# Four mergers in a two-layer block: gate turned by channel, squares on ScalarE, experts scattered back by block, and wide unread products in three waits of TensorE

## The diff under test

Gate: the squares of the branches move from GpSimd to ScalarE, between its copies. The hidden layer's rows start ahead of the statistics. Logits are made with channels as rows (four products of 128x512 for a group of four tiles), copied by ScalarE and turned by eight narrow products for each half. VectorE does all the mixing. The second half's hidden layer no longer waits for the first half's gates.

Experts: rows carry a 129th column, the token's number. The first layer is made turned, with the weights (copied by VectorE to a fixed place) as the stationary side, so nothing is turned afterwards. Each slot is scattered by token as soon as it is done (23 indirect DMAs), and four plain loads bring the tokens back.

Layer 1: its set-up of weights stands ahead of the expert slots; gain and shift of the fourth norm are folded into the weights, and that norm is joined with the third; transposes, value projections and the first query and key projection follow each group of tiles, in the same block.

Wide products: `keep_busy` puts products of 128x512 that nobody reads into three waits of TensorE: four in layer 0's attention, three ahead of the loop of layer 1, four after its first turn of the maxima.

```diff
+        def keep_busy(bank, wide, n):
+            for _ in range(n):
+                nc.tensor.matmul(PS[:, bank, :], ident, wide, start=True, stop=True)
...
-                    nc.gpsimd.tensor_tensor(SQUARES[3], VTK[:, :, :], VTK[:, :, :], ALU.mult).then_inc(a2_squared, 1)
...
+                        if key == ("fir", 7):
+                            F.wait_taken(act, key)
+                            for s, src in ((3, VTK), (1, LTK)):
+                                nc.scalar.activation(SQUARES[s], src[:, :, :], ACT.Square).then_inc(a2_squared, 1)
...
-                                    last = nc.tensor.matmul(PS[:, 4, at:at + 4],
-                                                            GH[:, g % 2 * NH + h, t * P:(t + 1) * P],
-                                                            GW[:, 0, h * 4:h * 4 + 4], start=True, stop=True)
...
+                    def logits(g):
+                        F.wait_empty(pe, ("lc", g))
+                        for h in range(NH):
+                            F.wait_taken(pe, ("hid", g, h))
+                            last = nc.tensor.matmul(PS[DK * h:DK * h + DK, 4, :], GW[:, h, :], GH[:, g % 2 * NH + h, :],
+                                                    start=True, stop=True)
+                        last.then_inc(a3_full, 1)
...
+                                last = nc.tensor.matmul(
+                                    PS[:, 7, at:at + 16].rearrange("p (h s) -> p h s", h=NH), LC[:, g % 2, t * P:(t + 1) * P],
+                                    ident.rearrange("p (h c) -> p h c", h=NH)[:, :, 0:4], start=True, stop=True)
...
-                        for s, src in enumerate((STK, LTK)):
+                        for s, src in enumerate((STK, LTK, DEL, VTK)):
...
+                            if p == 0:
+                                keep_busy(at, pb("w1")[:, 0:512], 4)
                                 pe.wait_ge(b_ones, 1)
...
-            NORMS = 4
+            NORMS = 3
...
-                    pool.wait_ge(moe_stored, 16 * len(GROUPS))
-                    for t in range(NT):
+                    for j in range(SLOTS):
+                        if j % 4 == 0:
+                            pool.wait_ge(m_slots, j // 4 + 1)
+                        F.wait_taken(pool, ("down", j))
                         nc.gpsimd.indirect_dma_start(
-                            MO[:, t, :], None, expert_out,
-                            bass.IndirectOffsetOnAxis(ap=PLACE[:, t:t + 1], axis=0)).then_inc(moe_back[t // 4], 16)
+                            by_token, bass.IndirectOffsetOnAxis(ap=SLOT_TO[:, j:j + 1], axis=0), EO[:, j, 0:D],
+                            None).then_inc(moe_stored, 16)
...
+                    sp.wait_ge(moe_stored, 16 * SLOTS)
+                    for g in range(NG):
+                        own = slice(4 * g, 4 * g + 4)
+                        sp.dma_start(MO[:, own, :], by_token[0:NT * P, :].rearrange("(t p) c -> p t c", p=P)[:, own, :])\
+                            .then_inc(moe_back[g], 16)
...
-                            last = nc.tensor.matmul(bank, XBT[:, j * P:(j + 1) * P],
-                                                    pb("w1")[:, bass.ds(expert[j] * DF, DF)], start=True, stop=True)
-                        elif kind == "turn":
+                            pe.wait_ge(m_w1, j + 1)
+                            for c in range(4):
+                                last = nc.tensor.matmul(bank[:, c * P:(c + 1) * P], W1C[:, j % 2, c * P:(c + 1) * P],
+                                                        XBT[:, j * P:(j + 1) * P], start=True, stop=True)
...
+                    pe.wait_ge(c_ready, 2)
+                    for g in range(NG):
+                        pe.wait_ge(m_applied, applied[2, g])
+                        for t in range(4):
+                            last = nc.tensor.transpose(PS[:, g, t * P:(t + 1) * P], NRM[:, 4 * g + t, :], ident)
+                        last.then_inc(c_turned, 1)
+                        pe.wait_ge(c_copied, g + 1)
+                        for t in range(4):
+                            last = nc.tensor.matmul(PS[:, 4 + g, t * (64 + H2):(t + 1) * (64 + H2)],
+                                                    TR[:, (4 * g + t) * P:(4 * g + t + 1) * P], WVE[:, :], start=True,
+                                                    stop=True)
+                        last.then_inc(c_proj, 1)
+                        if g == 0:
+                            project(PS[:, 0, :], 0).then_inc(c_qk0, 1)
...
+                        if isinstance(p, int) and p == 0:
+                            keep_busy(UM.bank(0), pc("wq"), 4)
...
                     UM.open_full(pe)
+                    keep_busy(UM.bank(0), pc("wq"), 3)
```

More of the change, by code:

```diff
@@ new lines, in logits_turned @@
+                    def logits_turned(x):
+                        F.wait_empty(pe, ("lt", x))
+                        for g in (2 * x, 2 * x + 1):
+                            F.wait_taken(pe, ("lc", g))
+                            for t in range(4):
+                                at = (g % 2 * 4 + t) * 16
+                                last = nc.tensor.matmul(
+                                    PS[:, 7, at:at + 16].rearrange("p (h s) -> p h s", h=NH), LC[:, g % 2, t * P:(t + 1) * P],
+                                    ident.rearrange("p (h c) -> p h c", h=NH)[:, :, 0:4], start=True, stop=True)
+                        last.then_inc(a3_full, 1)
@@ L962, in _ @@
+                    hidden_rows(0)
+                    pe.wait_ge(stat_root, 1)
+                    pe.wait_ge(sf_zero, 1)
+                    stats_turned(0)
+                    stats_turned(1)
+                    hidden_stats(0)
+                    hidden_rows(1)
+                    hidden_stats(1)
                     pe.wait_ge(a3_ready, 1)
                     identity_part(0)
[L964 to L988, removed]
-                                    last = nc.tensor.matmul(PS[:, 4, at:at + 4],
-                                                            GH[:, g % 2 * NH + h, t * P:(t + 1) * P],
-                                                            GW[:, 0, h * 4:h * 4 + 4], start=True, stop=True)
-                        last.then_inc(a3_full, 1)
@@ L993, in _ @@
+                    pe.wait_ge(a3_ready, 2)
+                    logits(0)
+                    pe.wait_ge(stat_root, 2)
+                    stats_turned(2)
+                    logits(1)
+                    stats_turned(3)
+                    logits_turned(0)
+                    hidden_rows(2)
+                    hidden_stats(2)
+                    hidden_rows(3)
+                    hidden_stats(3)
+                    logits(2)
                     identity_part(1)
+                    logits(3)
@@ L1085, in gate_ask @@
                     def gate_ask(x):
[L1086 to L1091, removed]
+                        F.wait_full(dve, ("lt", x))
+                        nc.vector.tensor_tensor(LG[:, :, :], PS[:, 7, 0:128].rearrange("p (t c) -> p t c", t=HALF),
+                                                rows(GB[:, :], HALF), ALU.add).then_inc(a3_dve, 1)
+                        F.wait_taken(dve, ("lt", x))
                         V.link(nc.vector.tensor_reduce(SM[:, 0, :], quad, AX.X, ALU.max))
@@ L1223, in build, with project, take_projections @@
         OB = sbuf(ctx, "OB", [P, NT, D])
+        OC = sbuf(ctx, "OC", [P, NT, D])
+        s4 = ctx.enter_context(ExitStack())
+        VXT = sbuf(s4, "VXT", [P, NT, VX])
+        CT = sbuf(s4, "CT", [P, NT, H2])
+        BS = sbuf(s4, "BS", [P, 5])
+        QT = sbuf(s4, "QT", [P, 4])
+        WQK = sbuf(s4, "WQK", [P, 2 * P])
+        SEL = sbufr(s4, "SEL", [P, H2])
+        Q = [sbuf(s4, f"Q{n}", [P, L]) for n in range(2)]
+        KZ = [sbuf(s4, f"KZ{n}", [P, 4, L]) for n in range(2)]
+        d_weights = sem("d_weights")
+        def project(bank, b):
+            for n in range(2):
+                last = nc.tensor.matmul(bank[:, n * L:(n + 1) * L], WQK[:, n * P:(n + 1) * P], TR[:, bass.ds(b * L, L)],
+                                        start=True, stop=True)
+            return last
+        def take_projections(bank, odd):
+            nc.scalar.activation(Q[odd][:, :], bank[:, 0:L], ACT.Identity, bias=BS[:, 4:5], scale=1.0 / math.sqrt(HD2))
+            for s_ in range(4):
+                last = nc.scalar.activation(KZ[odd][:, s_, :], bank[:, L:2 * L], ACT.Identity, bias=BS[:, s_:s_ + 1],
+                                            scale=QT[:, s_:s_ + 1])
+            return last
         sb = ExitStack()
@@ L1326, in _ @@
                     pool.wait_ge(b_gain, 1)
-                    nc.gpsimd.tensor_tensor(of_half(NRM, 0), of_half(NRM, 0), rows(pb("be1"), 8), ALU.add)\
+                    nc.gpsimd.tensor_tensor(of_half(YB, 0)[:, :, 0:D], of_half(NRM, 0), rows(pb("be1"), 8), ALU.add)\
                         .then_inc(b_affine, 1)
@@ L1599, in _ @@
                                 dve.wait_ge(b_affine, 1)
```

(135 more changed lines are left out.)

404 lines of the change are left out of this document (174 added, 230 removed).

## The computation

```python
# layer 0: gate of four branches, per token and head
stats = concat([_stats(t) for t in (local_short, local_long, delta_out, v_direct)])
logits = gelu(concat([hs, stats]) @ gW1 + gb1) @ gW2 + gb2
probs = softmax(logits / exp(log_temp)) * (1 - sum(floor)) + floor
o = probs[0]*local_short + probs[1]*local_long + probs[2]*delta_out + probs[3]*v_direct
...
# layer 0: 4-head attention with layer norms, then one of 8 experts per token
idx = argmax(xf @ Wg.T)
for e in range(E):
    m = (idx == e)[:, None]
    h = relu(xf @ W1[e] + b1[e])
    out = out + m * (h @ W2[e] + b2[e])
# layer 1: layer norm with gain and shift, then projections, 16 heads, softmax, values
```

## The kernel as it stood

| what | value |
|---|---|
| time, median of 3 runs (lowest, highest) | 1067.34 us (1062.24, 1077.14) |
| time of the profiled execution | 1077.39 us |
| its span | 1074.6 us |
| TensorE, products | 786.2 us busy, 73% |
| VectorE | 616.3 us, 57% |
| ScalarE | 439.7 us, 41% |
| GpSimd | 101.9 us, 9% |
| granted clock of TensorE, mean | 0.779 |
| gate of layer 0 | about 248 to 340 us of the span |
| attention of layer 0's feed-forward part, and sort | 340 to 478 us |
| 23 slots of experts | 478 to 544 us |
| return of the tokens, norms, set-up of layer 1 | 544 to 637 us |
| loop of layer 1's attention | 637 to about 885 us |

### One profiled run, no edit

The page is one execution under the profiler, slowest core; times in us unless marked ns, Lnnn a source line. Parts: engine busy times, 40 slices in busy tenths (PEclk is TensorE's granted clock), DMA queues, the critical chain, the costliest instruction groups (busy, mean ns, idle before and its releaser), DMA issues. The chain is left out here.

```text
span 1074.6 us, 15713 instructions
## 1 busy us (share of the span) xinstructions
PE 786.2 (73%) x5869; PEld 648.3 (60%) x5869; DVE 616.3 (57%) x1343; ACT 439.7 (41%) x916; POOL 101.9 (9%) x93
## 2 busy tenths in 40 slices
PE   3975869498942786529910288999999994748986
PEld 2435869496642586416710277888888884536765
DVE  4129999963465264403338533277777736467484
ACT  3334335143423464204425402255555551445554
POOL 0011106100210101040050020000000000100000
PEclk9996667597865777559965555599999997768989
DMA  6100410005001000020010200000000000000000
GB/s 168 19 0 2 90 46 2 1 2 231 1 0 60 0 2 1 5 90 21 20 49 8 111 1 1 1 2 2 1 0 1 2 1 1 0 1 1 1 20 20
DMA packets 28159, 26.39 MB, mean 25 GB/s; under 512 B 17344, under 2 KB 26304, under 8 KB 27328
## 3 DMA queue, kind: packets, MB, share of 16 engines
q1 hardware_dynamic: 27072, 23.43, 7.1%
q0 software_dynamic: 1024, 2.10, 0.7%
HBM read 20.31 MB, written 5.21 MB: 24 GB/s over the span
## 5 line engine op out<-in xcount | busy, mean ns | idle before, releaser
L2093 PEld LDWEIGHTS PS<-VXT,PT 128*128 128x128 f32 x1024 | 129.4, 205 | 17.3 <-issue 13.3
L2093 PE MATMUL PS<-VXT,PT 128*128 128x73 f32 (+1 forms) x1024 | 136.7, 290 | 4.0 <-ACT PT L2116 4.0
L2203 DVE TENSOR_REDUCE MX<-PS 128x2 f32<-128x512 f32 x128 | 81.6, 686 | 64.0 <-PE PS L2058 63.5
L2116 ACT ACTIVATE PT<-PS 128x512 f32<-128x512 f32 x128 | 68.6, 597 | 54.2 <-PE PS L2063 54.2
L2055 PE MATMUL PS<-Q,KZ 32*128 32x256 f32 x512 | 84.8, 430 | 1.9 <-ACT KZ L1866 1.9
L2058 PE MATMUL PS<-KZ,Q 32*128 32x256 f32 x512 | 82.2, 464 | 4.9 <-DVEq L116 3.1
L2063 PE MATMUL PS<-MR,SEL 32*128 32x256 f32 x256 | 63.8, 501 | 0.0
L2058 PEld LDWEIGHTS PS<-KZ,Q 32*128 32x128 f32 x512 | 51.0, 218 | 8.4 <-DVE MX L2203 3.9
L2129 ACT ACTIVATE UB<-PS 128x292 f32<-128x292 f32 x64 | 26.6, 415 | 62.9 <-PE PS L2093 62.9
L1889 PE MATMUL PS<-BD,PC 128*128 128x16 f32 x8 | 1.9, 377 | 66.3 <-DVE BD L1921 66.3
L2055 PEld LDWEIGHTS PS<-Q,KZ 32*128 32x128 f32 x512 | 42.5, 201 | 8.0 <-issue 2.3
(11 more groups left out here) (436 smaller groups left out, 1890.4 us busy)
## 6 DMA issues: line engine op xcount, KB each, us to landing
PB<-in_pb SPq DMA_DIRECT2D x1, 5016.0 KB, 17.5
PB<-in_pd SPq DMA_DIRECT2D x1, 2888.0 KB, 10.0
X<-in_x SPq DMA_DIRECT2D x2, 1024.0 KB, 4.8
X<-fir_rows SPq DMA_DIRECT2D x2, 1024.0 KB, 6.5
TR<-fir_rows SPq DMA_DIRECT2D x2, 1024.0 KB, 8.7
PA<-in_pa SPq DMA_DIRECT2D x1, 1731.0 KB, 8.6
PC<-in_pc SPq DMA_DIRECT2D x1, 1560.0 KB, 8.2
by_expert<-PA SPq DMA_DIRECT2D x1, 1472.0 KB, 10.3
```

The lines of the kernel that those rows point to most:

```text
L2093: last = nc.tensor.matmul(PS[:, UM.bank(n), col:col + VX], PT[:, k % 4, c, f * P:(f + 1) * P], v, start=(c == 0), stop=(c == 1))
L2116: nc.scalar.activation(PT[:, k % 4, :, :], PS[:, UM.bank(n), :].rearrange("p (c q) -> p c q", c=2), ACT.Exp).then_inc(c_act, 1)
L2203: nc.vector.tensor_reduce(MX[:, :, k], PS[:, UP_.bank(n), :].rearrange("p (f q) -> p f q", f=2), AX.X, ALU.max, negate=True).then_inc(p_dv ...
```

## Forecast, written ahead of the run

The prediction took the kernel as a chain of stages, each ending on its own path, and added their losses: gate 20, experts to first scores 38, wide products 18, sum 76 us, from 1067 to 991 us, between 966 and 1018.

## Timing with the edit

New time over old: 0.9474, so faster.

The kernel after takes 1013.02 us (median of 4 runs, 1008.61 to 1016.22) against 1068.09 us before; the ratio is 0.9474, with a 95% interval of 0.9396 to 0.9553. The forecast was 991 us, 966 to 1018 us. Against executions of before of 1059 to 1062 us the kernel after is 46 to 49 us shorter.

What follows compares the result with a forecast made beforehand.

Steps and rivals of the forecast that it cites:

- Gate, where logits by wide products, a shorter chain and all mixing on VectorE were to bring 20 us: Gate: wide logits take about half of 9.25 us, second hidden layer and statistics leave the chain, VectorE bounds; 20 us.
- The squares moved from GpSimd to ScalarE: Squares, placed on ScalarE by the change: counted as nothing.
- The 23 slots of experts without the turning: Expert slots, 2.7 us each: about 0.35 us of each goes, 8 us; set-up ahead delays them by 6 us.
- Return of the tokens, scattered during the slots: After the last slot, first token back 8.9 us later: the overlapping scatter saves 2 us.
- Norms and projections up to the first scores: First token back to layer 1's first scores: joined norm, folded gain, work following each group; 84 to about 50 us.
- Unread products in layer 0's attention: Layer 0's attention, clock at 0.52 for 12 us: lifting it early gives 5 us, before the products' own cost.
- Unread products at the loop of layer 1: Layer 1's loop, low stretch some 43 us, 23 at full clock: early lift gives 18 us; 18 counted for both places.

## Review

### Why the prediction was right in its range and optimistic in its terms

The kernel got 55 us faster by the medians (1068.09 to 1013.02), and 46 to 49 us against the executions of before of 1059 to 1062 us. The main cause of the gain is that the stages ahead of layer 1's loop are shorter. Between two executions whose loops are alike (245.4 and 244.8 us) the kernel went from a span of 1057.3 to 1006.9 us: 22.0 us off the way from the scatter by expert to the first scores, 15.1 off the gate, 10.6 off the stage ahead of it. The profile of the kernel after is of its shortest execution, so these are upper ends: in other profiles with the same code there, the stage ahead of the gate took up to 4 us more and the gate 2. The forecast was 76 us less, 991 us.

- *Gate, where logits by wide products, a shorter chain and all mixing on VectorE were to bring 20 us.* Right in its mechanism, too large by 5 to 7 us: 92.4 to 77.3 us, and to 79.5 in other profiles. The logits of one half took 9.25 us of narrow products before; they take two sets of 1.07 us and one of 1.96 after, 4.1 us, as "about half" had it. The first half's logits reach VectorE 3.3 us sooner, the second half's 7.6 us sooner after them (16.1 us behind in place of 23.7), the mixing by VectorE alone takes 1.1 us less, and the tail behind it 3.2 us less (22.2 in place of 25.4). Part of the 7.6 us is the clock: the first eight products of the second half's hidden layer took 5.2 us at a mean clock of 0.68 before and 3.7 us at 1.00 after. That VectorE alone mixes no slower than VectorE and GpSimd together fits the next point: beside GpSimd's multiplies, multiplies of VectorE over 1024 columns took up to 2.98 us, alone 1.22. The forecast had VectorE bound the stage; it did so only behind the logits, as it stood idle for 18.4 us ahead of the first and 3.6 us ahead of the second.
- *The squares moved from GpSimd to ScalarE, forecast nothing.* This step was wrong, in the kernel's favour. GpSimd's multiplies of 2048 columns, 3.74 us each, blocked three VectorE operations of the chain for which TensorE waited; each took 3.7 us in place of 0.40. With the squares put back on GpSimd in the kernel after, the stage took 248.3 us in place of 237.8 to 241.9, and the kernel took 1021.96 us. The Trainium skill, page "SBUF — State Buffer", section "SBUF: two separate sides", says that VectorE operations with two SBUF inputs and GpSimd operations that read SBUF take one pair of ports as an exclusive lock, for the whole instruction. By that rule the small operation waits for the end of the large one, and the trace agrees: 3.68 beside 3.74 us.
- *The 23 slots of experts without the turning, forecast 8 us, less 6 for the set-up ahead of them.* Right: 65.4 to 57.1 us (up to 58.9 in other profiles), and 6.7 us for the set-up.
- *Return of the tokens, scattered during the slots, forecast 2 us.* Right in kind, a little small: 8.9 to 5.7 us.
- *Norms and projections up to the first scores, forecast 84 to about 50 us.* This is the term that was most mis-sized: 84.0 to 66.7 us, 17.3 us in place of 34. 4.7 us of that are the three unread products, which the sum did not put here. Of the 12 us that are left, about half is shown to be ScalarE. Joining two norms took statistics off VectorE (42.99 us busy in the norms before, 36.65 after), but no operation off ScalarE: it writes the same eight tiles for a group, now all in one wave, and the copies for the projections come on top (28.44 us before, 31.87 after). VectorE now waits up to 4.5 us for it in a wave. With four of the eight left out, ScalarE's busy time in this stretch fell by 6.16 us and the stretch by 6.16 us, from 61.89 to 55.73. The forecast gave no count behind its 50 us and no wait for ScalarE. What the other 6 us are stays open, and so does how the 17.3 us divide between the joined norm, the folded gain, and transposes and projections that follow each group: no run has one of them without the others.
- *Unread products in layer 0's attention, forecast 5 us gross.* Wrong: nothing. They stood where TensorE had hardly any wait, took 6.12 us of the path, and the higher clock behind them gave back as much. Without these four alone the kernel took 1014.39 us in place of 1013.02, and the stage 113.4 in place of 113.0 us.
- *Unread products at the loop of layer 1, forecast 18 us, and 18 counted for both places.* The mechanism was right, and its baseline was wrong. They do lift the clock: without any of them the kernel took 1029.76 us, with a loop of 263.3 us in place of 244.8. But the forecast took the low stretch of one profile (an execution of 1077.39 us) for a fixed cost of the kernel before. Profiled twice more, at 1059.95 and 1056.26 us, that kernel had a loop of 245.4 us with no such products, since the clock had risen by itself. The stretch at 0.50 that parts the profiles is 38 us long (to about 698 in place of 660 us) and worth 17.5 us. Against such executions the products gain about 1 us in the loop and cost 4 ahead of it; against the first they gain about 14 in all. Added alone to the kernel before, they gave ten executions of 1059.14 to 1070.84 us, median 1066.12, beside thirteen of before of 1059.01 to 1079.86, of which seven were above 1075: the longest went, and the shortest got no shorter. The profiled execution's own time, above all three timed runs of before (1062.24 to 1077.14 us), was the sign that one could have read. The Trainium skill, page "TensorE: Matmul & The Clock Gate", section "What's actually happening", says that the point at which the clock rises differs between runs of one kernel. By that rule the length of one profile's low stretch is a draw, and these three profiles agree. They don't agree on its size: the section puts the spread at 0.5 us to either side, here the clock rose 38 us apart, and the measurement decides.

So that the time fell into the range was in part luck: a gain of 6 to 10 us that the forecast had put at nothing made up for part of three terms that were too large. With the squares alone back on GpSimd the kernel took 1021.96 us, outside the range of 966 to 1018. The kernel after without unread products took 1027.86 to 1033.39 us at mean clocks of 0.784 to 0.788 in all four executions; in the one that was profiled the clock stayed low in the loop, and why it rose early in none of them, as far as these clocks tell, while that of the kernel before did in part of its executions, stays open. So does why the gate ran at a mean clock of 0.63 in place of 0.70 when the squares alone were moved, which goes with 3 of the 5 us that gate and attention gave back.

### What to carry to other kernels

Ask of each operation on GpSimd not only when it ends but which VectorE operation runs beside it: a large multiply off the path can lengthen an operation of a chain on the path to its own duration (0.40 to 3.68 us here, three times). Count the operations that ScalarE keeps when norms are joined, and not only those that VectorE loses. Before the clock is counted as a cost or a gain, compare the profiled execution's time with the timed runs, and profile twice: a low stretch may be one draw of several. Here unread products paid only where they ended a long stretch at 0.50 (some 14 us in the loop), and not against executions in which the clock rose by itself; where TensorE did not wait, they were 6 us of work on the path that the clock just gave back.

### What the runs showed of the hardware that was not expected

- With no unread products the granted clock stayed at 0.50 from the first scores at 593 us to about 655 us, though from 620 to 650 us TensorE was busy for 10.00 of each 10.00 us with the loop's products of 32 rows and of 73 columns. Behind three unread products of 128x512 (4.90 us in all) the first 16 scores took 1.16 us in place of the 2.21 that they take at 0.50; from 600 to 605 us the clock was at 0.50 again, and behind four more (4.56 us) it stayed at 1.00.
- The same program, unchanged, had this low stretch in one execution and not in two others, 17.5 us apart, with all stages from the gate up to the loop within 0.5 us.
- Three VectorE operations of 228 to 234 columns, 0.40 us by themselves, took 3.67 to 3.68 us beside GpSimd multiplies of 3.74 us, one after the other: each time that GpSimd began the next multiply, VectorE got in one operation.
- The last of the 23 scatters at GpSimd starts 0.3 us after the end of the copy that releases it, and the tokens are back 5.7 us after the start of that copy in place of 8.9.
